# Weight scales from Gram products on TensorE, and low halves shared with GpSimd, in the opening of a fused embedding, attention and expert kernel

**Profile.** How to read it: one execution, slowest core, us unless ns; L and a number is a source line. 1 busy time by engine, 2 the same in 40 slices (tenths; PEclk the granted TensorE clock), 3 DMA queues, 4 the chain that set the end, 5 groups by cost and what they waited for, 6 DMA issues and landing times.

```text
span 2504.3 us, 44646 instructions
## 1 busy us (share of the span) xinstructions
PE 2410.1 (96%) x18052; PEld 1259.6 (50%) x18052; DVE 1865.5 (74%) x2724; ACT 1427.0 (57%) x1584; POOL 638.3 (25%) x700
## 2 busy tenths in 40 slices
PE   3689999999999999999999999999999999999996
PEld 1245555555555555555555555555555555555553
DVE  6677777777777777777777777777777777777775
ACT  4756666665545554555455555555555556554653
POOL 1014544541102322232223222322232223222200
PEclk9799999999999999999999999999999999999998
DMA  7000000001000000000000000000000000000000
GB/s 310 1 18 22 21 35 30 22 22 38 17 20 29 16 12 12 20 15 12 12 20 13 14 12 20 12 15 12 20 12 15 12 20 12 15 12 20 9 9 18
DMA packets 21781, 60.71 MB, mean 24 GB/s; under 512 B 2928, under 2 KB 11248, under 8 KB 20720
## 3 DMA queue, kind: packets, MB, share of 16 engines
q1 hardware_dynamic: 19440, 51.89, 5.4%
q0 software_dynamic: 2304, 8.39, 1.0%
HBM read 32.75 MB, written 27.53 MB: 24 GB/s over the span
## 4 chain that ended last, share of the span: by engine, by line
PE 85%; DVE 6%; issue 6%; ACT 2%; POOL 1%; DMA 1%; DVEq 0%; POOLq 0%; ACTq 0%
PE pj L1007 70%; PE ps_a L1015 4%; PE ps_t L1001 3%; PE ps_t L993 2%; PE ps_a L1016 2%; PE pj L1139 2%; PE ps_a L1118 1%; DVE area L595 1%; DVE area L514 1%; DVE stat L494 1%; ACT area L816 1%; DMA area<-in_table,idx_all 0%; POOL area L401 0%; DVE area L519 0%; DVE area L715 0%
## 5 line engine op out<-in xcount | busy, mean ns | idle before, releaser
L1007 PE MATMUL pj<-area 128*128 128x512 f16 x9216 | 2035.8, 381 | 25.1 <-DVE area L595 17.0
L1007 PEld LDWEIGHTS pj<-area 128*128 128x128 f16 x9216 | 891.9, 98 | 1083.7 <-issue 45.0
L401 POOL TENSOR_TENSOR area<-area,smax 128x1024 f32<-128x1024 f32 x48 | 91.9, 1914 | 1294.6 <-DVE smax L676 1294.6
L868 ACT ACTIVATE area<-d_hi 32x1024 f16<-32x1024 f16 x384 | 403.2, 1050 | 7.2
L868 ACT ACTIVATE area<-area 32x1024 f16<-32x1024 f16 x380 | 400.6, 1054 | 9.3
L514 DVE STREAM_TRANSPOSE area<-pj 128x512 f32<-128x512 f32 x288 | 307.0, 1068 | 48.0 <-PE pj L1007 47.9
L519 DVE SCALAR_TENSOR_TENSOR area<-area,biasT 128x1024 f32<-128x1024 f32 x144 | 203.9, 1416 | 5.2
L655 DVE SCALAR_TENSOR_TENSOR area<-pj,fac,area 128x512 f32<-128x512 f32 x96 | 67.7, 746 | 164.9 <-PE pj L1139 164.7
L932 ACT ACTIVATE hsT<-ps_a 128x128 f16<-128x128 f16 x47 | 13.0, 278 | 306.4 <-PE ps_a L1134 306.4
L1015 PEld LDWEIGHTS ps_a<-area 128*128 128x128 f16 x3072 | 177.6, 96 | 14.5 <-issue 4.5
L1015 PE MATMUL ps_a<-area 128*128 128x64 f16 x3072 | 182.7, 190 | 1.4 <-issue 1.4
(11 more groups left out here) (178 smaller groups left out, 2229.3 us busy)
## 6 DMA issues: line engine op xcount, KB each, us to landing
out_rows<-area SPq DMA_DIRECT2D x48, 512.0 KB, 2.6
area<-in_wq SPq DMA_DIRECT2D x2, 2048.0 KB, 12.7
area<-in_wk SPq DMA_DIRECT2D x2, 2048.0 KB, 23.7
area<-in_wv SPq DMA_DIRECT2D x2, 2048.0 KB, 33.4
area<-in_wb SPq DMA_DIRECT2D x2, 2048.0 KB, 42.2
area<-in_craw SPq DMA_DIRECT2D x32, 128.0 KB, 2.1
power_tables<-area SPq DMA_DIRECT2D x8, 288.0 KB, 2.1
area<-power_tables SPq DMA_DIRECT2D x32, 72.0 KB, 1.9
```

What stands on the lines that cost most here:

```text
L401: g.tensor_tensor(out=p3, in0=p3, in1=srec[:, :, None].broadcast_to([P, 32, 32]), op=ALU.mult) .then_inc(S["pnorm"], 1)
L868: a.activation(diag[q, part, :, q], src[q, :].rearrange("p (t b) -> p t b", b=32), ACT.Copy)\
L1007: ins = t.matmul(dst, xT[:, x, k, :], w[:, k, y, HALF * half:HALF * (half + 1)], start=(k == 0 and a == 0), stop=(stop and k == KC - 1 and ...
```

**Starting point.**

| | before |
|---|---|
| median of three runs | 2506.98 us (2505.61 to 2507.82) |
| the profiled execution | 2506.09 us, span 2504.3 us |
| TensorE (PE) matmul, busy | 2410.1 us, 96% of the span |
| VectorE (DVE) | 1865.5 us, 74% |
| ScalarE (ACT) | 1427.0 us, 57% |
| GpSimd (POOL) | 638.3 us, 25% |
| PE busy from 0 to 140 us, in stretches of 20 us | 1.54, 2.77, 14.21, 12.55, 7.83, 15.66, 11.96 us |
| ACT busy in the same stretches | 4.86, 9.73, 13.01, 18.92, 12.50, 14.91, 15.49 us |
| DVE busy in the same stretches | 7.90, 15.81, 17.06, 11.06, 12.93, 15.07, 16.32 us |
| granted PE clock in the same stretches | 1.00, 1.00, 0.99, 0.84, 0.57, 0.83, 0.74 |
| chain that ended last | PE 85%, DVE 6%, issue 6%, ACT 2% |

**Task.**

```python
def reference(x, x_txt, ...):
    h = _L0_tok_ref(A_abslog, A_phase, x, 1024)               # 4096 rows of 1024, from powers of a complex A
    h = concatenate([h, _L0_txt_ref(x_txt, ...)], axis=1)     # 2048 rows gathered from a table
    h = h + attn(layernorm(h), wq, bq, wk, bk, wv, bv)
    h = h + ffn(layernorm(h), W_base, gate_W, A, B)

# attn, of each row alone: 32 heads of 32; scores between the heads of one row
q, k, v = (hn @ w.T + b).reshape(B, S, 32, 32)
probs = softmax(einsum('bshd,bstd->bsht', q, k) / sqrt(32))
context = einsum('bsht,bstd->bshd', probs, v)
# ffn: hn @ W_base.T plus two of eight rank-8 experts, chosen by a softmax gate
```

**Modification.**

- The sum of squares of a weight is made by TensorE. `gram` takes the upper 16 bits of each float32 weight as bfloat16 and multiplies each 128x128 block's transpose with itself, 64 products into one PSUM tile; `trace_weight` on VectorE masks the diagonal and sums it per partition, and `total` adds the partitions by a product with ones. The largest of partial sums, found by `peaks`, is left out for the weights. The 16 Square passes of ScalarE are gone, and `QKV_DOWN` goes with the new scale.
- These pieces stand between the chunks of the weight before.
- GpSimd makes the low halves of chunks 3 and 6 of q, k and v, in two passes each (scale in place, subtract). VectorE makes the others, and ScalarE now makes every high half. `lows_done` is the wait for low halves from both engines.
- ScalarE clears `diag` by four Copy activations with scale 0.0, in place of a memset on GpSimd.
- The gathers of tiles 1 and 2 are issued once the first half of wq has landed.
- The norm and the transposes of tile 1 come later, the transposes after the scores of tile 0. The splitting of b moves into step 0: ScalarE's high halves after the placement of v, VectorE's low halves after the row sums, half of them before the first evacuation of tile 1.

The core of the diff:

```diff
+        POOL_CHUNKS = [KC * n + k for n in range(3) for k in (3, 6)]
+        def lows_done(eng, c):
+            by_pool = sum(x <= c for x in POOL_CHUNKS)
+            eng.wait_ge(S["wlo"], c + 1 - by_pool)
+            if by_pool:
+                eng.wait_ge(S["wlo_p"], by_pool)
@@ gpsimd
-            for i in range(3):
+            gather(0)
+            pool.wait_ge(S["wq0_in"], 16)
+            for i in range(1, 3):
                 gather(i)
             rstd(0, "stat1", mv1, rs1, "rstd1")
-            rstd(1, "stat1", mv1, rs1, "rstd1")
-            pool.wait_ge(S["experts"], 1)
-            g.memset(diag_words, 0.0).then_inc(S["diag0"], 1)
+            def weight_lo(name):
+                n = "qkvb".index(name)
+                for k in (3, 6):
+                    pool.wait_ge(S["whi"], KC * n + k + 1)
...
+                    g.tensor_scalar(raw, raw, up[:, n:n + 1], None, ALU.mult).then_inc(S["scaled"], 1)
+                    pool.wait_ge(S["scaled"], POOL_CHUNKS.index(KC * n + k) + 1)
+                    g.tensor_tensor(out=lo, in0=raw, in1=wsplit[name][:, k, 0, :], op=ALU.subtract).then_inc(S["wlo_p"], 1)
+            weight_lo("q")
+            weight_lo("k")
...
+            weight_lo("v")
+            rstd(1, "stat1", mv1, rs1, "rstd1")
@@ vector
+            def trace_weight(name):
+                n = "qkvb".index(name)
+                dve.wait_ge(S["gram"], 2 * n + 2)
+                link(v.tensor_tensor(on_diag, ps_norm[n][0], ident, ALU.mult))
+                v.tensor_reduce(traces[:, n:n + 1], on_diag, AX.X, ALU.add).then_inc(S["traced"], 1)
...
-            first_norm(1, 1, "gather1", 16)
-            norm_apply(1, 1, mv1, rs1, "rstd1", "xn1")
-            scale_weight("q")
-            weight_lo("q")
+            weight_lo("q", range(0, 5))
+            trace_weight("k")
+            weight_lo("q", range(5, 7))
+            scale_weight("k")
+            weight_lo("q", range(7, KC))
+            weight_lo("k", range(0, 2))
             evac(0, 0)
             evac(0, 1)
...
@@ vector, step
                     shifted_scores(j)
+                    if first:
+                        low_v(j)
                     row_sums(j)
+                if first:
+                    weight_lo("b", range(KC // 2))
                 if more:
                     evac(j + 1, 0)
+                if first:
+                    weight_lo("b", range(KC // 2, KC))
@@ scalar
-            sum_squares("q")
             weight_hi("q")
-            sum_squares("k")
             weight_hi("k")
             high_q(0)
-            place_q_hi(0)
-            sum_squares("v")
+            place(0, d_hi, "dq_hi", range(2))
+            weight_hi("v", range(KC // 2))
             act.wait_ge(S["biased"], 2)
             a.activation(kT2[:, 0, :], kvT, ACT.Copy).then_inc(S["k_hi"], 1)
-            weight_hi("v")
-            sum_squares("b")
+            weight_hi("v", range(KC // 2, KC - 1))
+            place(0, d_hi, "dq_hi", range(2, G))
+            weight_hi("v", range(KC - 1, KC))
             hi_of(1, x1T, "x1t_ps", "x1_hi", 6)
             high_v(0)
-            weight_hi("b")
@@ tensor
+            def gram(n, h):
+                pe.wait_ge(S[f"w{'qkvb'[n]}{h}_in"], 16)
+                for c in range(KC // 2 * h, KC // 2 * (h + 1)):
+                    top = stage(KC * n + c).bitcast(BF16).rearrange("p (e s) -> p e s", s=2)[:, :, 1]
+                    for e in range(0, D, P):
+                        ins = t.matmul(ps_norm[n][0], top[:, e:e + P], top[:, e:e + P], ...)
+            def total(n):
+                pe.wait_ge(S["traced"], n + 1)
+                t.matmul(ps_norm[n][1], ones, traces[:, n:n + 1], start=True, stop=True).then_inc(S["spread"], 1)
...
             spread(0, amax, 6)
+            gram(0, 0)
+            gram(0, 1)
+            total(0)
             transposes(0, "xn1", "x1t_ps")
-            spread_norm(0)
+            gram(1, 0)
             pe.wait_ge(S["x1_lo"], 1)
             for w in range(3):
...
                 for k in range(KC):
-                    pe.wait_ge(S["wlo"], KC * w + k + 1)
+                    if w > 0 and k == 1:
+                        gram(w + 1, 0)
+                    if k == 2:
+                        gram(w + 1, 1)
+                    if k == 5:
+                        total(w + 1)
+                    lows_done(pe, KC * w + k)
```

More of the change, by code:

```diff
@@ L45 @@
 NTOK = NTILE - NTEXT
-NQ = 4
 RB = 8
@@ L49 @@
 MB = RB * NM
-ACT_CHUNKS = {"q": (0, 1, 2, 4, 6), "k": tuple(range(KC)), "v": tuple(range(KC)), "b": tuple(range(KC))}
 VOCAB_OLD, VOCAB = 8000, 8032
@@ L55 @@
 W_TOP = 14
-QKV_DOWN = 2.0 ** -21
+QKV_DOWN = 2.0 ** -16
 P_SCALE = 2.0 ** 14
@@ L106, in build_kernel @@
         hsf = sb("hsf", [P, NL], F32)
-        ssq = hsf[:, 0:4 * NQ].rearrange("p (n k) -> p n k", n=4)
+        traces = hsf[:, 0:4]
         peak, spot = hsf[:, 16:17], hsf[:, 24:32]
@@ L169, in build_kernel @@
         assert RB * TW == 2 * MB and 6 * MB + 2 * NROW <= 1936
-        dump = prob.bitcast(BF16)
+        on_diag = mul[:, 0:P]
         tab_dram = nc.dram_tensor("power_tables", [P, NROW, TW], F32, kind="Internal").ap()
@@ L176, in build_kernel @@
         ps_a = ctx.enter_context(nc.psum_tensor("ps_a", [P, 2 * D], F32))
-        ps_norm = (ps_a[:, D:2 * D], ps_t[:, :])
+        ps_norm = [(ps_a[:, b:b + P], ps_a[:, b + HALF:b + HALF + 1]) for b in (D, 0, D, 0)]
         ps_g = ps_a[:, 0:NE + NL]
@@ L187, in build_kernel @@
         c_small c_idx c_ph c_abs c_one c_coef t_chain t_ang t_abs t_sin t_done
-        amax turned spot spread sumsq scale whi whd wlo neg diag0 experts
+        amax turned spot spread gram traced summed scale whi wlo wlo_p scaled neg diag0 experts coefs
         sv_done tokgen_ps h_tok stat1 rstd1 xn1 x1t_ps x1_hi x1_lo
@@ L382, in _ @@
             pool.wait_ge(S["c_idx"], 3)
-            for i in range(3):
+            gather(0)
+            pool.wait_ge(S["wq0_in"], 16)
+            for i in range(1, 3):
                 gather(i)
             rstd(0, "stat1", mv1, rs1, "rstd1")
-            rstd(1, "stat1", mv1, rs1, "rstd1")
-            pool.wait_ge(S["experts"], 1)
-            g.memset(diag_words, 0.0).then_inc(S["diag0"], 1)
-            pool.wait_ge(S["diag0"], 1)
+            def weight_lo(name):
+                n = "qkvb".index(name)
+                for k in (3, 6):
+                    pool.wait_ge(S["whi"], KC * n + k + 1)
+                    pool.wait_ge(S["scale"], n + 1)
+                    lo = wsplit[name][:, k, 1, :]
+                    raw = stage(KC * n + k)
+                    g.tensor_scalar(raw, raw, up[:, n:n + 1], None, ALU.mult).then_inc(S["scaled"], 1)
+                    pool.wait_ge(S["scaled"], POOL_CHUNKS.index(KC * n + k) + 1)
+                    g.tensor_tensor(out=lo, in0=raw, in1=wsplit[name][:, k, 0, :], op=ALU.subtract).then_inc(S["wlo_p"], 1)
             pool.wait_ge(S["gather2"], 16)
+            weight_lo("q")
+            weight_lo("k")
+            pool.wait_ge(S["diag0"], 4)
             pool.wait_ge(S["q_lo"], 1)
@@ L478, in peaks @@
                 dve.wait_ge(S["turned"], turn_no + 1)
-                link(v.tensor_reduce(peak[0:n], ps_norm[turn_no == 4][0:n, 0:P], AX.X, ALU.max))
+                link(v.tensor_reduce(peak[0:n], ps_a[0:n, D:D + P], AX.X, ALU.max))
                 v.tensor_scalar(spot[0:n, 0:n], ident[0:n, 0:n], peak[0:n], None, ALU.mult).then_inc(S["spot"], 1)
@@ L542, in magnitudes, with expert_hi @@
                 v.tensor_reduce(amax[:, 5:6], lb_in, AX.X, ALU.max, apply_absolute_value=True).then_inc(S["amax"], 1)
-            def expert_weights():
+            lb_hi, lb_lo = lb_split[:, 0, :], lb_split[:, 1, :]
+            cols = ((slice(0, NE), 4), (slice(NE, NE + NL), 5))
+            def expert_hi():
                 link(v.tensor_copy(pow2[:, 4:7], gmax[:, 7:10]))
                 scale_of(4, 3)
-                lb_hi, lb_lo = lb_split[:, 0, :], lb_split[:, 1, :]
-                cols = ((slice(0, NE), 4), (slice(NE, NE + NL), 5))
                 for c, k in cols:
@@ L553, in expert_weights, with expert_lo @@
                 link(v.tensor_scalar(lb_hi, lb_in, up[:, 6:7], None, ALU.mult))
+            def expert_lo():
                 for c, k in cols:
@@ L557, in expert_weights @@
                 link(v.scalar_tensor_tensor(lb_lo, lb_in, up[:, 6:7], lb_hi, ALU.mult, ALU.subtract))
+            def trace_weight(name):
[3 more added lines that the diff above has]
+                v.tensor_reduce(traces[:, n:n + 1], on_diag, AX.X, ALU.add).then_inc(S["traced"], 1)
+                dve.wait_ge(S["traced"], n + 1)
             def scale_weight(name):
                 n = "qkvb".index(name)
-                peaks(n + 1, NQ)
                 gb = gmax[:, n:n + 1].bitcast(I32)
-                link(v.tensor_reduce(gmax[:, n:n + 1], ps_norm[n == 3][:, HALF:HALF + NQ], AX.X, ALU.max))
+                dve.wait_ge(S["spread"], n + 2)
```

(119 more changed lines are left out.)

**Predicted.** TensorE bounds the steady loop but waits up to about 134 us; scores at 29.5 - 1.5 + 14.5 + 14.5 + 19 = 76 us instead of 105.6 save about 29 of 2507 us, giving 2478 us, range 2467 to 2491 us.

**Effect.** Run time went down by 0.56%.

| | median | range of runs | ratio to the kernel before, 95% interval |
|---|---|---|---|
| before | 2507.34 us | 2505.61 to 2507.82 | |
| after | 2492.68 us | 2491.74 to 2493.88 | 0.9944 [0.9932, 0.9956] |

The change makes the kernel 14.7 us faster. About 29 us were forecast. The profiled execution took 2491.74 us (span 2489.9 us), against 2506.09 us (span 2504.3 us) before.

The account below looks back on a forecast made before the run.

Parts of the forecast that it names:

- the term per weight: Opening, q to scores: eight high halves and two stalls, about 14.5 us per weight, for v another 5 us.
- GpSimd's chunks: Low halves in the opening: two passes each, at most 1.9 us per pass; each chunk stalls ScalarE about 2.6 us.
- The Gram products: Opening: 64 small products per weight on TensorE replace ScalarE's Squares, in gaps TensorE has.
- The first q projection: Opening: starts near 29.5 us, 12 us earlier, with Squares off ScalarE and a shorter chain ahead of the q scale.
- Step 0: From scores to the chain staying on TensorE: 28.4 us against 28.2 before, b's halves behind the softmax.
- The way to the other side: Opening: GpSimd's passes and q's placements hold v up, b's halves sit behind the softmax; 30 us given back, 2508 us.

**Why the prediction was right in its direction and wrong in its size.**

The kernel became 14.7 us faster (2507.3 to 2492.7 us) mainly because q's first product starts 11.6 us earlier, at 30.2 in place of 41.8 us; from it to the scores of tile 0 only 2.3 us more were won. The forecast was 2478 us, 29 us faster. It put the scores at 76 us, and they started at 91.7 us (105.6 before). These 15.7 us cover the whole miss of 14.7 us.

**The step that failed is the term per weight: 14.5 us for q, 14.5 for k, and 19 for v up to the scores.** It counted eight high halves of ScalarE back to back, two stalls of 2.6 us behind GpSimd's chunks, and for v some 5 us of other work. From the first high half of a weight to that of the next it took 18.5 us for q and 18.9 for k, and from v's first high half to the scores 26.7 us. Over this whole stretch of 64.2 us (27.5 to 91.7 us), for which 48 us were forecast:

| | forecast | measured in the kernel after |
|---|---|---|
| ScalarE's 24 high halves | 27.6 us | 27.0 us |
| ScalarE idle ahead of them behind GpSimd's chunks | 15.6 us | 13.3 us |
| ScalarE idle ahead of them otherwise, 9.1 us of it behind VectorE's low halves | 0 | 10.5 us |
| ScalarE's other work for tile 0, with its waits | about 5 us | 8.5 us |
| from the last high half to the scores | 0 | 5.0 us |

**Main cause of the miss: what VectorE and TensorE do between the halves was put at nothing.** VectorE has evacuations, bias additions and the next weight's scale between its low halves. The longest wait in k, 3.52 us, is for a low half that stood behind q's evacuations and bias, 3.5 us of work. v's last low half began at 89.0 us though its high half was made at 86.7 us, as b's scale stood ahead of it. This division is read from the trace; no run took VectorE's evacuations or scales away. But the runs bound it: without its stalls the forecast allowed 30.9 us from q's first product to the scores. With all low halves on VectorE it took 51.7 us, and with 62 of 64 Gram products per weight left out as well 47.6 us. VectorE's six further low halves can account for some 7.7 us of that (an estimate, six times 1.28 us), so about 9 us of the miss or more are neither GpSimd's nor the products'.

**GpSimd's chunks cost 9.4 us up to the scores, but this is not where the sum fell short.** Each pass was priced at no more than 1.9 us, from the 1.91 us of another operation, a product of a 128x1024 float32 tensor with a broadcast one. The scaling took 3.26 us in the mean (2.85 to 3.88) and the subtraction 2.23 us. The high half of chunk c + 2 may not overwrite a stage before the low half of chunk c is made, so ScalarE idled 4.42 and 4.15 us behind q's two chunks, where two stalls of 2.6 us were forecast. In k and v it idled only 0.90 and 3.78 us behind GpSimd, as it also waited for VectorE there: 13.3 us in all where six stalls of 2.6 us make 15.6. With the six chunks given to VectorE the scores started at 82.3 us and the kernel took 2483.8 us, 8.9 us less. With only the scaling pass left out it took 2487.4 us, 5.3 us less.

**The Gram products are not free.** The forecast put them in gaps that TensorE has. They stand in TensorE's queue between the chunks, and from k on they sit ahead of products whose halves are ready: 32 of them take 1.8 us at the full clock, and 3.3 us in the chain at 75.0 us, where the granted clock was 0.50, its lower level of 1.2 GHz (72 to 78 us), after an idle of 4.54 us. With 62 of 64 products left out the kernel took 2489.0 us, 3.7 us less. With that and without GpSimd's chunks it took 2478.0 us, 5.8 us less than without GpSimd's chunks alone, and the scores started at 77.9 us. That this last kernel takes the 2478 us of the forecast is a coincidence: it has none of the 15.6 us of stalls that the forecast held.

**The first q projection held.** It was forecast near 29.5 us and started at 30.2 us, 11.6 us before its old place. That ScalarE's Squares and the order of VectorE's work before them held the first scale back is read from the two traces (before, the first scale followed the fourth Square at 30.7 us and a VectorE pass of 3.97 us beside GpSimd's memset); no run isolated it.

**Step 0 held.** b's halves moved behind the softmax, in place of their old stretch ahead of it, and the forecast counted no net cost. From the first score product to the gate products of tile 0 it took 54.1 us against 54.8 us, and from the first score product to the end 2398.2 us against 2398.7. What was wrong there is only the picture. The forecast put the point from which the chain stays on TensorE 28.4 us behind the first score product (28.2 before). It came 53.0 us behind it: TensorE resumes after 25.0 us, but the chain runs mostly over VectorE for another 28 us.

**The way to the other side**, in which GpSimd, the placements of q and b's halves give back 30 us, did not come, but two of its parts did in part: GpSimd's passes, and its four copies of q's low half, which took 7.03 us instead of 4.32 us before v's chunk 3.

**What to carry to other kernels.**

When two engines hand chunks to each other, add up the chain from the work of both. ScalarE's high halves and its stalls behind GpSimd came out near their forecast sum (40.3 us against 43.2), and the miss lay in the other waits ahead of the high halves (10.5 us), in more of ScalarE's other work than was counted, and in the 5.0 us behind the last high half. The trace of the kernel before could have shown these last 5.0 us: there the last high half of v ended at 100.6 us and the scores started at 105.6.

Before work is shared with a second engine, price its instruction by its own row of the same operation, and look at what waits for it. GpSimd held 6 of 24 low halves and took 33 us for them, VectorE 5.6 us more for the same six, and as the buffers were only two chunks deep ScalarE idled 13.3 us behind GpSimd. Work put between others in an in-order queue costs its time as soon as the work behind it is ready, however idle the engine is on average. An opening that feeds a loop bound by one engine pays one for one: in four variants of this kernel, without GpSimd's chunks, without its scaling, without most Gram products, and without both chunks and products, the profiled execution became shorter by what the first score product moved, within 0.8 us. And a total that agrees with a forecast does not show that its terms do.

**What the runs showed of the hardware.**

GpSimd's multiplication of one tensor by a scalar per partition was slower than its operation on two tensors: 2.85 us at the least for 128x1024 float32, against 2.12 us at the least for the subtraction. The Trainium skill, GPSIMD Engine Reference, section 4.1, calls one-input work of GpSimd roughly line-rate and two-input work about 2x slower than VectorE; here the one-input pass was the slower one, and the measurement decides. VectorE ran beside every one of these scalings, so how long one takes undisturbed is not shown; two of them took 2.85 us beside different amounts of VectorE's work. The Trainium skill, GPSIMD Engine Reference, section 3.1, has some 2.6 cycles per element for two inputs at 1.2 GHz, which for 1024 elements makes 2.2 us as an estimate; the 2.12 to 2.45 us of the subtraction agree with it.

Some instructions of VectorE and GpSimd also held each other up. In the timeline of the kernel after:

```profile
42.51 0.94 DVE L610 TENSOR_SCALAR biasT<-biasT,up 128x32 f32<-128x32 f32 x1
...
63.45 1.41 DVE L610 TENSOR_SCALAR biasT<-biasT,up 128x32 f32<-128x32 f32 x1
...
86.27 2.04 DVE L606 SCALAR_TENSOR_TENSOR pow<-fac,gmax 128x1 f32<-128x1 f32 x1
```

With the six chunks on VectorE the same lines took:

```profile
L610 DVE TENSOR_SCALAR biasT<-biasT,up 128x32 f32<-128x32 f32 x3 | 0.7, 241 | 0.1
...
L606 DVE SCALAR_TENSOR_TENSOR pow<-fac,gmax 128x1 f32<-128x1 f32 x1 | 0.2, 159 | 0.0
```

A one-column instruction of 0.16 us took 2.04 us and ended at 88.31 us, where GpSimd's subtraction (86.17 + 2.12) ended at 88.29; the 1.41 us one ended at 64.86 us, behind GpSimd's at 64.82. These are on the path that makes the next weight's scale. It goes the other way too: GpSimd's scaling that began at 58.74 us, just behind a low half of VectorE, took 3.88 us, where the shortest took 2.85. The Trainium skill, SBUF — State Buffer, section "Who interferes with whom", says that the two engines share one pair of ports, that an instruction of VectorE with two inputs in SBUF contends with one of GpSimd that reads SBUF, and that against a two-port mode of VectorE whoever issues first has the pair for the whole instruction. These rows agree with it. Not every pair of instructions behaved so: a low half of VectorE with two inputs began at 33.78 us, inside GpSimd's scaling of 33.01 to 35.86 us, took 1.42 in place of 1.28 us, and ended first. What this holding alone cost the kernel was not measured apart from GpSimd's chunks.
